# The tail's first four tiles inside the attention's last slots, weights in ten pieces, and a scan with fourteen x buffers

## The edit

Four tail tiles (0 to 3, the "head") are quantised and turned in the attention's window slots 10 to 14 of the last window, and multiplied, rescaled, added and normed in slots 129 to 148 of the attention, four slots apart. Buffers of the attention that are free by then carry them. The weights of the low-rank FFN are loaded from slot 128 on in ten pieces instead of six, with a semaphore to each piece of V1 and U2, and the biases and the next context tiles move ahead too. The tail starts at slot -6 instead of -80, with tiles 4 to 8 begun five slots apart. In the scan the ring of x has fourteen buffers, the fetch runs one tile further ahead, statistics too, and the norm comes first in ScalarE's step. The diff, cut to its core:

```diff
 
-XR = 12
+XR = 14
 XT = 14
 
...
-        self.axs = [sb("a_xs%d" % i, [128, 1024], F32) for i in range(8)] + self.cxs
+        own = [sb("a_xs%d" % i, [128, 1024], F32) for i in range(10)]
+        self.axs = own[6:10] + self.cxs + own[0:6]
...
-    for n in range(4, 12):
+    for n in range(4, 13):
         fetch(n)
     E.dma_start(out=m.cw[:], in_=d.conv_w[:]).then_inc(s.ld_conv, 16)
     E.dma_start(out=m.cb[:], in_=d.conv_b[:]).then_inc(s.ld_conv, 16)
     for n in range(NT + 4):
-        if n >= 4 and n + 8 < NT:
-            fetch(n + 8)
+        if n >= 4 and n + 9 < NT:
+            fetch(n + 9)
         if n == 28:
             for i in range(4):
                 E.wait_ge(s.xio[i], x_stored(i))
-                E.wait_ge(s.xio[8 + i], x_stored(20 + i))
+                E.wait_ge(s.xio[4 + i], x_stored(18 + i))
                 E.dma_start(out=m.cxs[i][:], in_=tiles(d.x1)[i]).then_inc(s.tile_io[i], 16)
         for c in scan_steps(n):
...
     norm(5)
     for n in range(NT + 4):
+        if n + 6 < NT:
+            norm(n + 6)
         if n + 1 < NT and n % 4 == 3:
             project(n // 4 + 1)
         for c in scan_steps(n):
...
                 read_piece(E, m, s, W_SCAN, m.a_ring, m.a_scr, m.f_acc, m.f_rs, F_MEAN, c)
         if 1 <= n <= NT:
             rescale(n - 1)
-        if n + 6 < NT:
-            norm(n + 6)
         if 3 <= n < NT + 3:
             put(n - 3)
...
     stats(5)
+    stats(6)
     take(4)
     for n in range(NT + 4):
         if n == 14:
             mean_sums(E, s, W_SCAN, m.f_acc[0], 32, 1, 0)
             mean_close(E, s, own, m.psU[0], m.f_mwc[:, 0:1], m.f_rs[:, 0:1], 32, 1)
-        if n + 6 < NT:
-            stats(n + 6)
+        if n + 7 < NT:
+            stats(n + 7)
         if n + 5 < NT:
             take(n + 5)
...
+HEAD = 4
+HSLOT = 16 * NW + 1
+def head(u, d):
+    n, rest = divmod(u - HSLOT - d, 4)
+    return n if rest == 0 and 0 <= n < HEAD else None
+def head_measured(u):
+    for n in range(2 * HEAD):
+        if u == (16 * (NW - 1) + 4 + n if n < HEAD else 16 * (NW + 1) + n - HEAD):
+            return n
+    return None
+def head_quantise(E, m, s, n):
+    E.wait_ge(s.o_small, 1)
+    if n >= 2:
+        E.wait_ge(s.o_turn, n - 1)
+    else:
+        E.wait_ge(s.q_turn, 2 * NT)
+    E.activation(m.bzt[n % 2][:], m.ocs[n], AF.Identity, bias=m.cmagic[:],
+                 scale=m.osm[0][:, 6, n:n + 1]).then_inc(s.o_z, 1)
+def head_flip(E, m, s, n):
+    wait_bankx(E, s, ("turn", NT + n))
+    E.wait_ge(s.o_z, n + 1)
+    for c in range(8):
+        ins = E.transpose(m.bpsX[:, c, :], m.bzt[n % 2][:, 128 * c:128 * (c + 1)], m.idh[:])
+    ins.then_inc(s.o_turn, 1)
+def head_take(E, m, s, n):
+    if n == 0:
+        E.wait_ge(s.b_pp, 24 * (NW - 1))
+    E.tensor_scalar(m.bxqT[0][:, :, 128 * n:128 * (n + 1)], m.bpsX, -MAGIC, None,
+                    ALU.add)._wait_ge(s.o_turn, n + 1).then_inc(s.o_take, 1)
+def head_multiply(E, m, s, n, half):
+    if n == 0 and half == 0:
+        E.wait_ge(s.b_ev_v, 16 * NW)
+        E.wait_ge(s.b_ev_s, 16 * NW)
+        E.wait_ge(s.b_vev, 8 * NW)
+    if half == 0:
+        E.wait_ge(s.o_take, n + 1)
+        if n:
+            E.wait_ge(s.o_tl, n)
+    for c in range(8):
+        ins = E.matmul(m.psP[half], m.bxqT[0][:, c, 128 * n:128 * (n + 1)],
+                       m.tern["o"][:, c, 512 * half:512 * (half + 1)], start=(c == 0), stop=(c == 7))
+    ins.then_inc(s.o_mm, 1)
+def head_close(E, m, s, own, n, half):
+    ins = E.bn_stats(m.bbst[:, n, half, :], m.psP[half])._wait_ge(s.o_mm, 2 * n + half + 1)
+    if half:
+        ins.then_inc(*own.step())
+        E.bn_aggr(m.bmv[0][:, n, :], m.bbst[:, n])._wait_ge(*own.last()).then_inc(s.o_cl, 1)
+def head_close_small(E, m, s, own, n):
+    v, sm, cl = m.bsm[0], m.osm[0], m.bmv[0]
+    E.tensor_scalar(v[:, 2, n:n + 1], cl[:, n, 1:2], sm[:, 8, n:n + 1], 1e-5, ALU.mult, ALU.add)._wait_ge(
+        s.o_cl, n + 1).then_inc(*own.step())
+    E.tensor_tensor(v[:, 5, n:n + 1], v[:, 2, n:n + 1], m.expo[:, 0, 0:1], ALU.pow)._wait_ge(
+        *own.last()).then_inc(*own.step())
+    E.tensor_tensor(v[:, 3, n:n + 1], v[:, 5, n:n + 1], sm[:, 7, n:n + 1], ALU.mult)._wait_ge(
+        *own.last()).then_inc(*own.step())
+    E.tensor_scalar(v[:, 4, n:n + 1], cl[:, n, 0:1], -1.0, v[:, 3, n:n + 1], ALU.mult, ALU.mult)._wait_ge(
+        *own.last()).then_inc(s.o_pm, 1)
+def head_leave(E, m, s, n):
+    v = m.bsm[0]
+    if n:
+        E.wait_ge(s.o_x3, n)
+    E.activation(m.otl, m.psPP[:], AF.Identity, bias=v[:, 4, n:n + 1], scale=v[:, 3, n:n + 1])._wait_ge(
+        s.o_pm, n + 1).then_inc(s.o_tl, 1)
+def head_residual(E, m, s, n):
+    x = m.fxs[n]
+    E.wait_ge(s.xio[n], fx_loaded(n))
+    E.tensor_tensor(x[:], m.otl, x[:], ALU.add)._wait_ge(s.o_tl, n + 1).then_inc(s.o_x3, 1)
+def head_stats(E, m, s, own, n):
+    x = m.fxs[n]
+    E.bn_stats(m.bbst[:, n, 0, :], x[:, 0:512])._wait_ge(s.o_x3, n + 1)
+    E.bn_stats(m.bbst[:, n, 1, :], x[:, 512:1024]).then_inc(*own.step())
+    E.bn_aggr(m.bmv[1][:, n, :], m.bbst[:, n])._wait_ge(*own.last()).then_inc(s.x_aggr, 1)
+def head_small(E, m, s, own, n):
+    v, mv = m.bsm[0], m.bmv[1]
+    E.tensor_scalar(v[:, 6, n:n + 1], mv[:, n, 1:2], 1e-5, None, ALU.add)._wait_ge(
+        s.x_aggr, NT + n + 1).then_inc(*own.step())
+    E.tensor_tensor(v[:, 7, n:n + 1], v[:, 6, n:n + 1], m.expo[:, 0, 0:1], ALU.pow)._wait_ge(
+        *own.last()).then_inc(*own.step())
+    E.tensor_scalar(v[:, 8, n:n + 1], mv[:, n, 0:1], -1.0, v[:, 7, n:n + 1], ALU.mult, ALU.mult)._wait_ge(
+        *own.last()).then_inc(s.x_small, 1)
+def head_norm(E, m, s, n):
+    v = m.bsm[0]
+    if n >= 2:
+        E.wait_ge(s.x_turn, NT + n - 1)
+    E.activation(m.bzt[n % 2][:].bitcast(BF16), m.fxs[n][:], AF.Identity, bias=v[:, 8, n:n + 1],
+                 scale=v[:, 7, n:n + 1])._wait_ge(s.x_small, NT + n + 1).then_inc(s.x_norm, 1)
+def head_turn(E, m, s, n):
+    if n:
+        E.wait_ge(s.x_take, NT + n)
+    E.wait_ge(s.x_norm, NT + n + 1)
+    for c in range(8):
+        ins = E.transpose(m.hpsT[:, c, :], m.bzt[n % 2][:, 128 * c:128 * (c + 1)].bitcast(BF16), m.ident[:])
+    ins.then_inc(s.x_turn, 1)
+def head_accept(E, m, s, n):
+    E.tensor_copy(m.bxqT[1][:, :, 128 * n:128 * (n + 1)], m.hpsT)._wait_ge(
+        s.x_turn, NT + n + 1).then_inc(s.x_take, 1)
...
             E.wait_ge(s.q_z, 2 * NT)
             for b in range(2):
                 E.wait_ge(s.c_out[b], 16 * 8)
-            for n in range(8):
+            for n in range(4):
                 tail_fetch_c(E, m, s, d, n)
+            for n in range(4):
+                tail_fetch_x(E, m, s, d, n)
+            for n in range(4, 8):
+                tail_fetch_c(E, m, s, d, n)
+        if u == 16 * NW:
+            E.wait_ge(s.o_z, 4)
+            E.wait_ge(s.b_S, 16 * (NW - 1))
+            E.dma_start(out=m.b1[:], in_=d.b1[:]).then_inc(s.ld_const, 16)
+            E.dma_start(out=m.b2rep[:], in_=d.b2[:].broadcast_to([128, 1024])).then_inc(s.ld_const, 16)
+        if u >= 16 * NW and u % 4 == 2 and u < 16 * (NW + 1):
+            tail_fetch_c(E, m, s, d, 8 + (u - 16 * NW) // 4)
+
+
+def tail_fetch_x(E, m, s, d, n):
+    if n >= XT:
+        E.wait_ge(s.xio[n % XT], fx_stored(n - XT))
+    E.dma_start(out=m.fxs[n % XT][:], in_=tiles(d.x2)[n]).then_inc(s.xio[n % XT], 16)
...
         if k + 1 < NW and 10 <= i < 14:
             attn_quantise(E, m, s, 4 * (k + 1) + i - 10)
-        if k == NW - 1 and i in (8, 10, 12, 14):
-            if i == 8:
+        n = head(u, 3)
+        if n is not None:
+            head_leave(E, m, s, n)
+        n = head(u, 6)
+        if n is not None:
+            head_norm(E, m, s, n)
+        n = head_measured(u)
+        if n is not None and n < HEAD:
+            if n == 0:
                 E.wait_ge(s.q_turn, 2 * NT - 1)
-            ctx_squares(E, m, s, (i - 8) // 2, m.bzt[0][:].bitcast(BF16))
+            ctx_squares(E, m, s, n, m.bzt[0][:].bitcast(BF16))
+        elif n is not None:
+            if n == HEAD:
+                E.wait_ge(s.o_mm, 2 * HEAD)
+            ctx_squares(E, m, s, n, m.bxqT[0][:, 0:2, :].rearrange("p c t -> p (c t)"))
+        if k == NW - 1 and 10 <= i < 14:
+            head_quantise(E, m, s, i - 10)
...
-        if k == NW - 1 and i in (8, 10, 12, 14):
-            ctx_maxima(E, m, s, (i - 8) // 2)
+        n = head(u, 7)
+        if n is not None:
+            head_accept(E, m, s, n)
+        n = head(u, 4)
+        if n is not None:
+            head_stats(E, m, s, own, n)
+        for half in range(2):
+            n = head(u, 1 + half)
+            if n is not None:
+                head_close(E, m, s, own, n, half)
+        n = head_measured(u)
+        if n is not None:
+            ctx_maxima(E, m, s, n)
+        if k == NW - 1 and 11 <= i < 15:
+            head_take(E, m, s, i - 11)
...
+        if k == NW - 1 and 11 <= i < 15:
+            head_flip(E, m, s, i - 11)
+        n = head(u, 7)
+        if n is not None:
```

(151 more changed lines are left out.)

83 lines of the change are left out of this document (32 added, 51 removed).

## The computation

```python
x = x + ln(state_space(ln(x)))          # the scan
x = x + ln(conv_ffn(ln(x)))             # ternary weights, 8-bit activations
x = x + ln(attention(ln(x)))            # q, k, v and output by bitlinear, softmax over the 16 heads
x = x + ln(lowrank_ffn(ln(x)))

def bitlinear(x, w):                    # act_quant: by the row's maximum to +-127; w to -1, 0, 1
    return einsum(act_quant(rmsnorm(x)), weight_quant(w))
def lowrank_ffn(x):                     # U1 1024x256, V1 256x4096, U2 4096x256, V2 256x1024
    return gelu(x @ U1 @ V1 + b1) @ U2 @ V2 + b2
```

## Baseline

| | |
|---|---|
| time, median of 3 runs | 2413.11 us (2407.15 to 2417.1) |
| profiled execution | 2410.38 us, span 2408.8 us on its slowest core |
| spans of the 8 cores | 2383.4 to 2408.8 us |
| busy: PE, DVE, ACT, POOL | 2068.4, 1841.5, 1606.6, 1097.6 us (86, 76, 67, 46%) |
| TensorE clock, mean of the core | 0.945 |

### One profiled run, no edit

One profiled execution on the slowest core, in us unless ns is written; L12 is line 12 of the kernel. 1 busy time (PEld: TensorE's weight loads), 2 busy tenths in 40 slices (PEclk: granted clock), 3 DMA queues, 4 the chain that ended last, 5 costly groups with the idle time before them and its releaser, 6 DMA issues.

```text
span 2408.8 us, 37448 instructions; the slowest of 8 cores (2383.4 to 2408.8 us)
## 1 busy us (share of the span) xinstructions
PE 2068.4 (86%) x11460; PEld 993.6 (41%) x11460; DVE 1841.5 (76%) x3184; ACT 1606.6 (67%) x2462; POOL 1097.6 (46%) x1440
## 2 busy tenths in 40 slices
PE   4888756699999999999998599999996489999985
PEld 2333323244444444444443245555554134444432
DVE  6677858999999999999896658888877356666543
ACT  4676469565656565656795648777887267777664
POOL 3666720345656565656545621111100445666645
PEclk8998979799999999999999899999997699999997
DMA  9788678010112020201466545555464921222212
GB/s 294 248 283 278 218 268 291 30 53 36 70 36 70 36 71 35 79 27 54 144 206 218 210 88 124 114 112 108 75 154 90 192 93 66 105 106 99 78 45 88
DMA packets 155724, 300.50 MB, mean 125 GB/s; under 512 B 77534, under 2 KB 83678, under 8 KB 155532
## 3 DMA queue, kind: packets, MB, share of 16 engines
q1 hardware_dynamic: 144504, 276.07, 37.3%
q10 hardware_dynamic: 5044, 16.79, 1.7%
q0 software_dynamic: 5984, 5.24, 1.5%
HBM read 227.29 MB, written 75.50 MB: 126 GB/s over the span
## 4 chain that ended last, share of the span: by engine, by line
PE 43%; DVE 26%; POOL 9%; issue 7%; DMA 6%; ACT 6%; SPq 2%; POOLq 0%; DVEq 0%; ACTq 0%
PE c_psH L1324 11%; PE c_psO L1358 10%; PE b_psP L1881 5%; DVE c_cv L1180 3%; PE f_psH L2321 2%; PE f_psQ L2334 2%; DVE c_mnb L1194 2%; PE f_psO L2302 2%; PE b_psP L1889 2%; DVE c_w L496 2%; DVE c_mxb L1193 2%; DVE c_h2b L1216 1%; DVE c_cv L1182 1%; DVE b_sm L1530 1%; DVE b_mx L1814 1%
## 5 line engine op out<-in xcount | busy, mean ns | idle before, releaser
L1324 PE MATMUL c_psH<-c_xqT,c_w 128*128 128x512 bf16 x2048 | 501.4, 389 | 66.3 <-DVE c_cv L1182 65.1
L1324 PEld LDWEIGHTS c_psH<-c_xqT,c_w 128*128 128x128 fp8e4 x2048 | 198.3, 99 | 320.1 <-issue 109.7
L1081 ACT ACTIVATE c_cv<-c_psH,c_cw 128x512 f32<-128x512 f32 x256 | 175.2, 684 | 198.3 <-PE c_psH L1324 197.9
L1358 PE MATMUL c_psO<-c_w,c_h2b 128*128 128x512 fp8e4 x1024 | 243.3, 383 | 15.6 <-DVE c_h2b L1216 12.2
L1358 PE MATMUL c_psO<-c_w,c_h2a 128*128 128x512 fp8e4 x1024 | 244.3, 383 | 0.0
L1769 ACT ACTIVATE b_pr<-b_psS,b_nb,b_scl 128x128 bf16<-128x128 f32 x512 | 192.8, 468 | 66.0 <-DVE b_nb L1820 65.4
L1180 DVE SCALAR_TENSOR_TENSOR c_cv<-c_psH,c_cw,c_cv 128x510 f32<-128x510 f32 x256 | 188.9, 738 | 61.1 <-ACT c_cv L1081 60.2
L1881 PE MATMUL b_psP<-b_xqT,c_w 128*128 128x512 bf16 x1024 | 231.6, 379 | 3.3 <-DVE b_xqT L1666 1.8
L2134 ACT ACTIVATE f_hs<-f_psH,f_b 128x512 bf16<-128x512 f32 x256 | 168.1, 685 | 80.3 <-PE f_psH L2321 79.9
L1182 DVE SCALAR_TENSOR_TENSOR c_cv<-c_psH,c_cw,c_cv 128x510 f32<-128x510 f32 x256 | 191.6, 748 | 9.1
L1097 ACT ACTIVATE c_ur<-c_uf,cmagic 128x512 f16<-128x512 f32 x256 | 179.4, 711 | 25.2 <-DVE c_h2b L1216 11.9
(11 more groups left out here) (314 smaller groups left out, 4432.0 us busy)
## 6 DMA issues: line engine op xcount, KB each, us to landing
c_h2b<-c_w2t SPq DMA_DIRECT2D x58, 512.0 KB, 5.8
c_xs<-x SPq DMA_DIRECT2D x52, 512.0 KB, 4.3
c_xr<-x SPq DMA_DIRECT2D x32, 512.0 KB, 3.3
x<-c_xr SPq DMA_DIRECT2D x32, 512.0 KB, 2.6
c_h2a<-x SPq DMA_DIRECT2D x8, 2048.0 KB, 10.6
b_ctx<-b_cx SPq DMA_DIRECT2D x32, 512.0 KB, 3.9
c_h2a<-b_ctx SPq DMA_DIRECT2D x32, 512.0 KB, 4.4
a_xs<-x SPq DMA_DIRECT2D x24, 512.0 KB, 7.4
```

What stands on the lines that cost most here:

```text
L1081: E.activation(m.cv[i % 4][:], m.psH[i % 2][:], AF.Identity, scale=m.cw[:, 1, i:i + 1])._wait_ge(s.c_up, g + 1).then_inc(s.c_mid, 1)
L1324: ins = E.matmul(h[:], m.w1[:, c, 128 * i:128 * (i + 1)], m.cxqT[k % 2][:, c, :], start=(c == 0), stop=(c == 7))
L1358: ins = E.matmul(o[:, 512 * half:512 * (half + 1)], m.h2[k % 2][:, c, 128 * t:128 * (t + 1)], m.w2[:, c, 512 * half:512 * (half + 1)], sta ...
```

## On the chip

The edit saved 2.6% of the run time.

| | before | after |
|---|---|---|
| median | 2411.73 us (4 runs, 2407.15 to 2417.1) | 2347.97 us (4 runs, 2344.22 to 2349.83) |
| ratio | | 0.9741, 95% interval 0.9721 to 0.9762 |
| span of the profiled execution, slowest core | 2408.8 us (core 3) | 2344.7 us (core 6) |
| TensorE clock, median of the cores of either die | 0.949, 0.948 | 0.957, 0.956 |

Executions in which the cores of a die ran at a lower clock than the others are left out of every median here.

A forecast was written before the change was run, and what follows sets the result against it. The prediction took nothing to be at its limit at the handover, and the scan to be near two limits, DMA and TensorE. Handover -75 + 20 + 13 + 4 = -38 us, scan -5: 2413 to 2370 us, range 2350 to 2392.

The forecast's parts named there:

- the scan's term: Scan: one more tile of slack for stores and the norm ahead of the weight pieces save 5 us.
- The handover's gross gain: Between attention and first gelu: about 75 us go, some 9 us stay for window 0's low-rank product and copies.
- The attention's lengthening: Attention's last slots: head tiles' added work, of which some 12 us fit into gaps, lengthens them by 20 us.
- the tail's: Tail: tiles 4, 5 and most of 6 among hidden products add 13 us, stalls between tiles 4 us.
- The feared collision: Attention's last slots take 55 us more, late weights hold first hidden products: 2430 us; slower given 0.03.

## Review

### Why the time fell more than predicted

The main cause of the measured outcome is at the handover from attention to tail: the first four tiles of the tail and its weight loads run under the attention's last slots, so that the wait from the last context product to the first gelu falls from 86.9 to 9.4 us. Of these 77.5 us, 39.9 come back as a longer attention and a longer tail. With this part alone the kernel took 2371.7 us where the kernel before took 2405.7 on the same chip, 34 us less. The other 28 us are the scan's, where 5 had been forecast: this is where the forecast failed.

- **The failed step is the scan's term: "I give it 5 us".** With the scan put back as before the kernel takes 28 us more than with it (2371.7 us against 2343.4, the latter by the ratio). The forecast named both mechanisms and then priced them together from averages: "DMA is 0.86 busy and TensorE 50.5 us of 60", taken as near two limits. Neither held the scan. DMA went on to a share of 0.96 and from 286 to 317 GB/s in the same stretch. TensorE stayed at 51.7 us of 60 there and yet got through 279 matmuls instead of 256. Over the whole scan it idled about 17 us less in the median of the cores, and its 1090 matmuls took about 5 us less. The waits pointed there beforehand: on the slowest core TensorE waited 32.8 us for the norm alone.
- **The larger part is the norm's place.** In ScalarE's step it stood behind two or three weight pieces, the rescaling of a tile and, in every fourth step, the copy of a product of TensorE. A late piece or product made the norm late, and the norm made TensorE wait. Put first, with the ring still at twelve buffers, it takes 17.8 us off, and TensorE's wait for it falls from 38.0 to 0.3 us. ScalarE's own wait for that product, 17.5 us, goes too. Which of the pieces and the product counted for more was not tried. Most of TensorE's wait comes back as one for ScalarE's copy of the states (from 1.5 to 30.8 us), so the 38 us of waits are no measure of what their removal brings.
- **The smaller part is the order in SyncE's queue, as far as the runs show.** The two buffers bring 9.7 us. Issuing the weight loads ahead of the fetch that waits for a store, with no buffer added, brings 9.5 us, and either way ScalarE waits less for weight pieces (53.2 us before, 36.7 and 39.0 after). So what stands behind a wait counts, and it is likely, though not shown, that the buffers work by it too.
- **The handover's gross gain was right.** It was said that 75 us between attention and first gelu would go and about 9 us stay, for the low-rank product of the first window. The medians of the cores show 77.5 us gone and 9.4 left.
- **The attention's lengthening was put too small and the tail's too large, and it is luck that the errors cancel.** The last slots were given 20 us more; they took 29.7. The forecast added the head's work to the busy shares and let 12 us of it fill gaps. But each head tile is a chain through four engines' queues, and the next one's projection waits for the buffer of this one, so that four slots took 13 to 13.6 us instead of 5.9. In stretches of 20 us no engine is over 0.76 busy there afterwards. Only the last 17 us, at 0.83 on VectorE, are near one engine's limit. The tail proper was given 13 us for tiles that now begin later and 4 us for stalls between them; it took 10.2. In sum -38 us were forecast, -37.6 us is what the medians of the cores give, and -34 us what the kernel with this part alone measured.
- **VectorE's early wait for the bias b2, whose load stood in the chain for 14.31 us, was about a third of the handover's net gain.** Moving that wait alone to its first use, in the kernel before, gained 12 us of the 34. The rival, that the late loads and not the serial tiles made the handover long, is answered by it: the projections of the four tiles still stood 12 to 23 us apart behind the attention.
- **The feared collision did not come.** It was said that the added work and ten loads issued by GpSimd might stretch the last slots by 55 us and make the first hidden products wait for weights. The last slots took 29.7 us more, and in the chain of the kernel after, the first gelu stands behind the low-rank product, its copy and the first hidden product only.
- **The slowest core gains more than the median one.** In the one profiled execution of each kernel the eight cores end the scan within 19 us of each other before (283.7 to 302.7 us) and within 9.4 us after (267.6 to 277.0). The slowest thus gains 25.7 us there, the median one 22.1, and the metric takes the slowest.

### What to carry to other kernels

In a queue that runs in order, ask of each wait what stands behind it that does not need it: a norm behind a weight read, a weight load behind a fetch that waits for a store, a tile's first steps behind a constant used much later each cost 10 to 18 us here, and reordering needed no buffer. A busy share of 0.85 is not a limit (DMA went from 0.86 to 0.96 here); look at the waits before giving a term little, and then at what will be waited for next. When work is moved under another stage, price the chain's links through the other stage's slots, and what the next piece of that work waits for, and not only the busy time that fits into its gaps.

### What the runs showed of the hardware

The granted clock did not go by TensorE's busy time alone in these rows. Before, TensorE ran at 0.50 from 1840 to 1880 us with 14.07 and 1.44 us of 20 busy, and reached only 0.91 by 1960. With the head's projections among the attention's products it was busy 12.75 and 11.49 us of 20 and ran at 0.74 and 0.76, and it was at full speed from 1880 on. The eight matmuls of half a head projection took 3.57 us in the stretch from 1830.68 us, where the clock was 0.50 (the 1.2 GHz level). A whole projection of 16 matmuls took 3.45 us at 1781.40 us of the kernel before, where it was 1.00 (2.4 GHz).

The issue of one and the same 16 KB load on SyncE's queue took 8.67 us in one place, 0.91 in another and 0.75 in a third, and where it was moved away the next transfer took 6.08 us to issue. It is so on all eight cores: 5.12 to 8.67 us for the load in the kernel after, 4.50 to 6.08 for the store in its place. The Trainium skill, DMA: Bandwidth & Descriptors, section Issuing engines are not separate DMA queues, says that transfers of all issuing engines interleave on the same 16 DMA engines, and that issue time is usually small beside the transfer. The first part fits the context loads and weight loads that were on their way then (DMA share 0.89 in the slice from 1800 us of the kernel after); for the second, 8.67 us of issue for 16 KB is a case where it is not small. What held the queue was not tried further.
